# One-hot slot rows per choice, a later place for the weighted sums, stacks awaited by group, and PSUM banks dealt 4 to 2

**Trace summary.** How to read it: one execution, slowest core, us unless ns; L and a number is a source line. 1 busy time by engine, 2 the same in 40 slices (tenths; PEclk the granted TensorE clock), 3 DMA queues, 4 the chain that set the end, 5 groups by cost and what they waited for, 6 DMA issues and landing times.

```text
span 1296.3 us, 21903 instructions
## 1 busy us (share of the span) xinstructions
PE 1062.8 (82%) x6620; PEld 674.6 (52%) x6652; DVE 894.8 (69%) x2276; ACT 589.7 (45%) x1038; POOL 432.9 (33%) x586
## 2 busy tenths in 40 slices
PE   5899989999999989789787978528910898989987
PEld 3477767777777767534343433217800444434434
DVE  3778878886888689686777777651123887786733
ACT  3366746774675657034343434405400344444442
POOL 2055425433542545022222221427063122222310
PEclk9799999999999989689999998758955799999999
DMA  5000000000000003703020310014215021313000
GB/s 135 1 1 2 1 1 0 0 0 1 0 0 0 18 1 89 180 14 91 15 75 21 85 59 1 1 16 70 51 39 134 10 80 36 88 36 88 2 7 26
DMA packets 60789, 47.75 MB, mean 37 GB/s; under 512 B 14604, under 2 KB 57136, under 8 KB 60720
## 3 DMA queue, kind: packets, MB, share of 16 engines
q1 hardware_dynamic: 57744, 42.33, 12.5%
q0 software_dynamic: 2976, 4.61, 2.3%
HBM read 33.76 MB, written 12.58 MB: 36 GB/s over the span
## 4 chain that ended last, share of the span: by engine, by line
PE 58%; DVE 21%; issue 11%; DMA 3%; POOL 2%; SPq 2%; ACT 2%; DVEq 1%; POOLq 0%; ACTq 0%
PE values L919 9%; PE scores L881 9%; PE values L905 7%; PE work L843 7%; PE work L852 6%; PE scores L877 4%; DVE MX L1620 3%; PE values L1210 2%; PE scores L884 2%; PE work L1021 2%; DVE sums L1667 1%; PE work L854 1%; PE scores L882 1%; DMA W<-in_w 1%; DVE work L1612 1%
## 5 line engine op out<-in xcount | busy, mean ns | idle before, releaser
L748 POOL TENSOR_TENSOR PL<-full,PH 128x512 fp32r<-128x512 f32 x160 | 206.1, 1290 | 283.8 <-ACT PH L1344 283.6
L1368 ACT ACTIVATE PS<-scores 128x512 f32<-128x512 f32 x320 | 185.1, 597 | 229.6 <-PE scores L877 229.3
L759 POOL TENSOR_SCALAR_AFFINE_SELECT PS<-PS 128x256 f32<-128x256 f32 (+1 forms) x320 | 131.1, 414 | 396.1 <-ACT PS L1368 395.6
L1620 DVE TENSOR_REDUCE MX<-work 128x1 f32<-128x512 f32 (+2 forms) x384 | 179.3, 506 | 65.3 <-PE work L854 62.6
L852 PE MATMUL work<-KS,QS 72*128 72x512 bf16 (+3 forms) x512 | 146.2, 328 | 63.9 <-DMA KS<-k_pieces 42.8
L919 PE MATMUL values<-PS,VS 128*32 128x512 f32 (+3 forms) x1024 | 183.5, 465 | 7.4 <-POOL PS L759 7.2
L1343 ACT ACTIVATE full<-scores 128x512 f32<-128x512 f32 x160 | 95.5, 597 | 136.7 <-PE scores L884 78.4
L1612 DVE CUSTOM_DVE_ANT_0 work<-work,causal 128x128 f32<-128x128 f32 (+3 forms) x256 | 120.3, 506 | 37.4 <-PE work L852 36.3
L877 PE MATMUL scores<-QS,KS 108*128 108x512 bf16 (+3 forms) x512 | 129.3, 317 | 10.4 <-DVE QS L1644 6.0
L1667 DVE RECIPROCAL sums<-sums 128x128 f32<-128x128 f32 x128 | 120.8, 944 | 0.0
L852 PEld LDWEIGHTS work<-KS,QS 72*128 72x128 bf16 x512 | 53.0, 103 | 102.7 <-issue 49.3
(11 more groups left out here) (209 smaller groups left out, 2079.3 us busy)
## 6 DMA issues: line engine op xcount, KB each, us to landing
QS<-q_pieces SPq DMA_DIRECT2D x96, 96.0 KB
KS<-k_pieces SPq DMA_DIRECT2D x96, 96.0 KB
k_pieces<-piece SPq DMA_DIRECT2D x40, 128.0 KB, 2.4
q_pieces<-piece SPq DMA_DIRECT2D x24, 128.0 KB, 2.4
W<-in_w SPq DMA_DIRECT2D x1, 2048.0 KB, 8.9
exp_out<-sums SPq DMA_DIRECT2D x8, 256.0 KB, 2.3
rows_home<-yT SPq DMA_DIRECT2D x4, 256.0 KB, 2.3
out<-X SPq DMA_DIRECT2D x4, 256.0 KB, 2.3
```

The costliest lines, as they stand in the source:

```text
L748: nc.gpsimd.tensor_tensor(PL[:, n % P_RING, :], full[:, n % FULL_RING, :], PH[:, n % P_RING, :].bitcast(F32), ALU.subtract).then_inc(s.low ...
L759: nc.gpsimd.affine_select(blocks, blocks, [[0, blocks.shape[1]], [1, P]], ALU.is_ge, nought, base=0, channel_multiplier=-1).then_inc(s.cau ...
L1368: nc.scalar.activation(PS[:, n % PS_RING, :], st[n % ST_BANKS][:, :], ACT.Exp, scale=HD_S ** -0.5).then_inc(s.probs.sem, 1)
L1620: last = v.tensor_reduce(MX[:, g % 2, i, h % GROUP:h % GROUP + 1], src[:, c:c + w], AX_X, ALU.max, negate=True)
```

**Starting point.**

- median of 3 executions: 1296.71 us (1293.71 to 1298.46)
- profiled execution: own time, span: 1298.02 us, 1296.3 us
- busy over the span: TensorE 82%, VectorE 69%, ScalarE 45%, GpSimd 33%
- TensorE, VectorE busy in 200 to 300 us (stage A): 98.2, 83.7 of 100 us
- TensorE, VectorE busy in 800 to 820 us (in B2): 10.8, 19.3 of 20 us
- TensorE, VectorE busy in 950 to 1000 us (before C): 4.8, 18.1 of 50 us
- TensorE, VectorE busy in 1050 to 1100 us (stage C): 44.7, 38.5 of 50 us

**Computes.**

```python
x = x + attn0(layernorm(x))               # latent kv, 16 heads of 64, causal softmax
# block in the place of the first ffn
x2 = h + attn(layernorm(h))               # 16 heads of 8, rotary, causal
flat = layernorm(x2).reshape(-1, d)
gates = softmax(flat @ Wgate)
_, top_inds = top_k(gates, 2)
mask = zeros((N, E), bool).at[arange(N)[:, None], top_inds].set(True)
pos = cumsum(mask.astype(int32), axis=0) * mask - 1
keep = (pos < capacity) & mask
exp_in = zeros((E, capacity, d)).at[e_flat, p_eff].set(flat[t_flat], mode='drop')
hmid = gelu(einsum('ecd,edf->ecf', exp_in, W1) + b1[:, None, :])
exp_out = einsum('ecf,efd->ecd', hmid, W2) + b2[:, None, :]
gate = gates[t_flat, e_flat] * keep[t_flat, e_flat]
moe = zeros((N, d)).at[t_flat].add(exp_out[e_flat, p_g] * gate[:, None])
# second layer
x = x + attn1(layernorm(x))               # 16 heads of 8, causal
x = x + ffn1(layernorm(x))                # silu-gated, int32 weights times 1/127
```

**Modification.** The place of a token is now reduced to one number per choice before the one-hot rows are made: 12 tiles x 2 choices x 128 places, for three sequences at once, in place of 4 x 8 x 128 for one sequence. The expert goes into the numbers that the one-hot row is multiplied with, so one product covers all experts (8 of them per sequence, 64 columns wide, for 32 with 8 columns). The table of place numbers is float32 and is loaded with the experts' weights, which wait for the end of the values of A. The token numbers of sequence 0 are found after B2 with those of 1 and 2. The weighted sums of sequence 1 stand behind the split of the queries and keys of C. The first maxima of B and C wait for the stacks of their own group of heads, not for all four. Of the eight PSUM banks one goes from the scores (3 to 2) to the work ring (3 to 4).

```diff
-CONSTS, TABLES = 3, 7
-FIRST_STEPS, LAST_STEPS = 50, 41
+CONSTS, TABLES = 3, 6
+FIRST_STEPS, LAST_STEPS = 51, 42
...
-ST_BANKS = 3
+ST_BANKS = 2
 PV_BANKS = 2
-WORK_BANKS = 3
+WORK_BANKS = 4
...
+LATER_GROUPS = range((AHEAD - 1) // GROUP_TILES + 1, GROUPS)
+
+
+def groups_at(m):
+
+    return [m // GROUP_TILES] if m % GROUP_TILES == 0 else []
...
-SPOT_STEPS, FIRST_IDS_STEP, HOME_STEP = (26, 30, 40), 36, 38
+HOME_STEP = 27
...
-LAST_ROUTING = ["ids1", "ids2", f"hT{B - 1}", "logits", "count", f"ids{B - 1}"]
+LAST_ROUTING = [*(f"ids{k}" for k in range(B - 1)), f"hT{B - 1}", "logits", "count", f"ids{B - 1}"]
...
-             ("spots", [P, 2, TILES, EXPERTS, P], BF16), ("over", [P, ROUTED, EXPERTS, SLOT_TILES + 1], F32),
-             ("tile_of", [P, ROUTED, EXPERTS, SLOT_TILES], F32), ("ids", [P, ROUTED, EXPERTS, 2, SLOT_TILES], BF16)])
+             ("spots", [P, B * TILES, CHOICES, P], BF16), ("iota", [P, P], F32),
+             ("ids", [P, CHOICES, ROUTED, EXPERTS, 2 * SLOT_TILES], BF16),
+             ("over", [P, CHOICES, ROUTED, SLOT_TILES + 1], F32), ("number", [P, CHOICES, ROUTED, 2, SLOT_TILES], F32),
+             ("inside", [P, CHOICES, ROUTED], F32), ("place", [P, CHOICES, ROUTED], F32),
+             ("fits", [P, CHOICES, ROUTED], F32), ("base", [P, CHOICES, ROUTED], F32)])
...
+            sp.wait_ge(A2.pv.sem, A2.pv.at(0, ST_TILES))
             for dst, src in ((bo[:, :], c_bo.to_broadcast([P, C])), (Wg[:, :], w_gate), (W1[:, :, :], w1.rearrange("e d f -> d e f")),
                              (b1s[:, :, :], b1.rearrange("p (e f) -> p e f", e=EXPERTS)),
-                             (W2[:, :, :], w2.rearrange("(a p) c -> p a c", p=P))):
+                             (W2[:, :, :], w2.rearrange("(a p) c -> p a c", p=P)), (iota[:, :], iota_d)):
...
+            def first_maxima(s, passes, before=None):
 
                 for m in range(AHEAD):
+                    if before is not None:
+                        before(m)
                     max_scores(s, 0, f"max{m}", m, passes)
...
-                for e in range(EXPERTS):
-                    to = work[s.work.bank(name)][:, e * 2 * SLOT_TILES:(e + 1) * 2 * SLOT_TILES]
-                    for i in range(TILES):
-                        t = batch * TILES + i if batch < B - 1 else i
-                        last = pe.matmul(to, spots[:, batch % 2, i, e, :], ids[:, t, e, :, :].rearrange("p a i -> p (a i)"),
-                                         start=i == 0, stop=i == TILES - 1)
+                to = work[s.work.bank(name)][:, 0:EXPERTS * 2 * SLOT_TILES]
+                pairs = [(c, i) for c in range(CHOICES) for i in range(TILES)]
+                for c, i in pairs:
+                    t = batch * TILES + i
+                    last = pe.matmul(to, spots[:, t, c, :], ids[:, c, t % ROUTED, :, :].rearrange("p e k -> p (e k)"),
+                                     start=(c, i) == pairs[0], stop=(c, i) == pairs[-1])
...
-                stacked(B0, 0, range(GROUPS))
-                first_maxima(B0, stacks)
+                first_maxima(B0, stacks, lambda m: stacked(B0, 0, groups_at(m)))
+                stacked(B0, 0, LATER_GROUPS)
...
-                if n == FIRST_IDS_STEP:
-                    sources_of(M0, M0, 0, 0)
...
-            for k in range(1, B - 1):
-                sources_of(M1, M0, k, k)
+            for k in range(B - 1):
+                sources_of(M1, M0, 0, k)
...
-                stacked(C0, 0, range(GROUPS))
-                first_maxima(C0, stacks)
+                first_maxima(C0, stacks, lambda m: stacked(C0, 0, groups_at(m)))
+                stacked(C0, 0, LATER_GROUPS)
...
             def slots(s, step, tiles, start):
 
                 s.work.wait_ready(dve, 0, "count")
                 count = bank(s, "count")[:, 0:tiles * EXPERTS].rearrange("p (i e) -> p i e", e=EXPERTS)
-                fits, slot, mine = lg[:, 0:tiles, :], rank[:, 0:tiles, :], maskf[:, 0:tiles, :]
-                ge, one, hi = over[:, 0:tiles], tile_of[:, 0:tiles], inside[:, 0:tiles, :]
-                v.tensor_tensor(mine, count, mine, ALU.mult)
-                v.tensor_scalar(fits, count, float(CAP), None, ALU.is_le)
-                v.scalar_tensor_tensor(slot, count, float(CAP), by_expert(1, tiles), ALU.min, ALU.add
-                                       ).then_inc(free(s, "count"), 1)
+                both, each = chosen[:, :, 0:tiles, :], some[:, :, 0:tiles, :]
+                at, ge, hi, num = place[:, :, 0:tiles], over[:, :, 0:tiles, :], inside[:, :, 0:tiles], number[:, :, 0:tiles]
+                shape = [P, CHOICES, tiles, SLOT_TILES]
+                v.tensor_tensor(each, both, twice(count), ALU.mult).then_inc(free(s, "count"), 1)
                 s.work.wait_copied(dve, 0, "count")
-                step(v.tensor_tensor(ge, expand(mine, SLOT_TILES + 1), table_row(starts, tiles), ALU.is_ge))
+                step(v.tensor_reduce(at, each, AX_X, ALU.add))
+                step(v.tensor_tensor(ge, at.rearrange("p c (i o) -> p c i o", o=1).to_broadcast(shape[:3] + [SLOT_TILES + 1]),
+                                     starts.rearrange("p (o u k) -> p o u k", o=1, u=1).to_broadcast(shape[:3] + [SLOT_TILES + 1]),
+                                     ALU.is_ge))
+                v.tensor_reduce(hi, ge[:, :, :, 1:SLOT_TILES], AX_X, ALU.add)
+                one = num[:, :, :, 1, :]
                 step(v.tensor_tensor(one, ge[:, :, :, 0:SLOT_TILES], ge[:, :, :, 1:], ALU.subtract))
-                v.tensor_scalar(ids[:, 0:tiles, :, 0, :], one, own_row, None, ALU.mult)
-                numbers = own_tile[:, start:start + tiles].rearrange("p (i o u) -> p i o u", o=1, u=1)
-                v.tensor_tensor(ids[:, 0:tiles, :, 1, :], one, numbers.to_broadcast([P, tiles, EXPERTS, SLOT_TILES]), ALU.mult)
-                step(v.tensor_reduce(place_of(tiles), ge[:, :, :, 1:SLOT_TILES], AX_X, ALU.add))
-                step(v.scalar_tensor_tensor(hi, place_of(tiles), -float(P), mine, ALU.mult, ALU.add))
-
-            def place_of(tiles):
-                return some[:, 0, 0:tiles, :]
-
-            def spots_of(s, step, batch, first):
-
-                v.tensor_tensor(spots[:, batch % 2], expand(inside[:, first:first + TILES, :], P), table_row(iota[:, :], TILES),
-                                ALU.is_equal).then_inc(s.spots.sem, 1)
+                v.scalar_tensor_tensor(hi, hi, -float(P), at, ALU.mult, ALU.add)
+                step(v.tensor_scalar(num[:, :, :, 0, :], one, own_row, None, ALU.mult))
+                for c in range(CHOICES):
+                    v.tensor_tensor(spots[:, start:start + tiles, c, :],
+                                    hi[:, c, :].rearrange("p (i o) -> p i o", o=1).to_broadcast([P, tiles, P]),
+                                    iota[:, :].rearrange("p (o k) -> p o k", o=1).to_broadcast([P, tiles, P]), ALU.is_equal)
+                    tile = own_tile[:, start:start + tiles].rearrange("p (i o) -> p i o", o=1)
+                    last = v.tensor_tensor(num[:, c, :, 1, :], num[:, c, :, 1, :], tile.to_broadcast([P, tiles, SLOT_TILES]),
+                                           ALU.mult)
+                step(last)
+                for c in range(CHOICES):
+                    wide = [P, tiles, EXPERTS, 2 * SLOT_TILES]
+                    last = v.tensor_tensor(
+                        ids[:, c, 0:tiles, :, :],
+                        chosen[:, c, 0:tiles, :].rearrange("p i (e o) -> p i e o", o=1).to_broadcast(wide),
+                        num[:, c].rearrange("p i a k -> p i (a k)").rearrange("p i (o k) -> p i o k", o=1).to_broadcast(wide),
+                        ALU.mult)
+                last.then_inc(s.spots.sem, 1)
...
             def homes(step, tiles, start):
 
                 both, each = chosen[:, :, 0:tiles, :], some[:, :, 0:tiles, :]
-                at, now = place[:, :, 0:tiles], slice(start, start + tiles)
-                step(v.tensor_tensor(each, both, twice(rank[:, 0:tiles, :]), ALU.mult))
-                step(v.tensor_reduce(at, each, AX_X, ALU.add))
-                v.tensor_copy(from_slot[:, :, now], at)
-                step(v.tensor_tensor(each, both, twice(lg[:, 0:tiles, :]), ALU.mult))
-                step(v.tensor_tensor(each, each, twice(gates[:, 0:tiles, :]), ALU.mult))
-                return v.tensor_reduce(weight[:, :, now], each, AX_X, ALU.add)
+                at, now, off, fit = place[:, :, 0:tiles], slice(start, start + tiles), base[:, :, 0:tiles], fits[:, :, 0:tiles]
+                rows = order[:, 1:2, :].rearrange("p a (o e) -> p a o e", o=1).to_broadcast([P, CHOICES, tiles, EXPERTS])
+                step(v.tensor_tensor(each, both, rows, ALU.mult))
+                step(v.tensor_reduce(off, each, AX_X, ALU.add))
+                v.scalar_tensor_tensor(from_slot[:, :, now], at, float(CAP), off, ALU.min, ALU.add)
+                v.tensor_scalar(fit, at, float(CAP), None, ALU.is_le)
+                step(v.tensor_tensor(each, both, twice(gates[:, 0:tiles, :]), ALU.mult))
```

(44 more changed lines are left out.)

**Predicted.** The prediction saw four places, each with another limit: VectorE and GpSimd's corners, bare routing, last gather, weights' load. Gains 2.5 + 3.5 + 3 + 9.5 + 2 - 0.5 = 20 us gave 1277 us, range 1264 to 1288.

**Effect.** The kernel now needs 2.7% less time.

The changed kernel takes 1263.32 us (median of 4, 1256.07 to 1265.25) against 1297.59 us: a ratio of 0.9731 with a 95% interval of 0.9687 to 0.9775, so 34 us less. The forecast was 1277 us, 20 us less, with a range of 1264 to 1288; the direction was right, the gain 14 us larger.

What follows compares the result with a forecast made beforehand.

Steps and rivals of the forecast that it cites:

- some 2 us in B and C: In B and C: the fourth work bank should give some 2 us.
- the prediction had 18: All terms but the fourth work bank: 2.5 + 3.5 + 3 + 9.5 - 0.5 us.
- The strongest way to be slower: Two score banks: TensorE waits for ScalarE, 0.12 us at 320 small tiles, 38 us, about 1315 us; slower overall 0.04.
- the full stretch of VectorE: Last sequence of B, 800 to 820 us: VectorE busy 19.3 of 20 us; cheaper one-hot operations gain 2.5 us.
- GpSimd's causal corners: Last sequence of B: two corners last 4.43 us together beside the third one-hot operation, TensorE waits; 3.5 us gained.
- The routing behind B: After B, the fourth sequence's routing before the fetches: shorter one-hot operations and fewer products gain 3 us.
- the forecast of 9.5 us: Before C: queries' split no longer waits for sequence 1's sum; last gather and sum hold VectorE to about 992 us.
- 0.5 us lost to one more load: Start of B: the chain hangs on the weights' load, so groups give nothing; one more load costs 0.5 us.

**Why the direction was right and the gain too small.**

**The main cause of the gain is the fourth work bank**, which the prediction put at "some 2 us in B and C". The kernel before with the banks dealt 4 to 2 and nothing else took 1278.3 us against 1299.1 beside it: 20.7 us. In the changed kernel, taking this one bank away (three work banks, two score banks) costs 20 us: 0.9886 of the kernel before, against 0.9731. All other parts together, with the banks left at three and three, gave 14.3 us, where the prediction had 18. So the step that failed is the 2 us of the fourth bank, a size and not a mechanism: the prediction named the ring and gave its worth without a row. TensorE's waits for VectorE's maxima were there to be read. Over the whole span of the kernel before its matmuls waited 34.7 us for a bank of which a maximum was still to be taken; with the banks dealt 4 to 2 alone, 4.2 us. In two sequences of C before (120 us) weight loads waited 6.0 us for such a bank in front of the maxima and 2.0 us in front of the queries' and keys' products. With the change 1.0 us is left and the stretch is 114.5 us; with three and three put back the waits are there again, 6.0 us in 4 waits. VectorE is busy 77% of that stretch (92.8 of 120 us), but its work comes in bursts (norms, splits of queries and keys) that stand ahead of the maxima; a deeper ring lets TensorE run on through a burst. The Trainium skill ("Perfetto Trace Analysis", section "Matmuls") says that independent groups of matmuls should rotate through different PSUM banks so that one group's evacuation overlaps the next group's matmuls. The trace agrees: with three banks in rotation the waits were 34.7 us, with four 4.2 us, and the kernel took 1.6% less.

**The score bank was free.** The strongest way to be slower was that TensorE would wait for ScalarE with two score banks, at 38 us. With three work banks and two score banks the kernel took 1284.5 us (0.9886 of the kernel before), with three and three 1284.7 us (0.9874): no price. Matmuls of the kernel before waited 0.4 us for ScalarE to free a score bank, in the whole span. Weight loads for scores waited far longer, 14.1 us in two sequences of C before and 15.9 us after, and that cost nothing.

**The last sequence of B** was put at 2.5 us for the full stretch of VectorE and 3.5 us for GpSimd's causal corners, 6 us. With the banks left as they were it became 7.4 us shorter (87.6 to 80.2 us), so the sum was near; its split was not, and that is luck. The prediction counted one of the three one-hot operations as holding corners. The other two had held them as well, for 3.48 and 5.88 us:

```profile
811.05 3.48 POOL L759 TENSOR_SCALAR_AFFINE_SELECT PS<-PS 128x256 f32<-128x256 f32 x1 [1.06 <-ACT PS L1368]
...
818.86 5.88 POOL L759 TENSOR_SCALAR_AFFINE_SELECT PS<-PS 128x128 f32<-128x128 f32 x3 [2.07 <-ACT PS L1368]
```

TensorE's matmuls waited 6.1 us for corners in this sequence before, and 0.2 us with the change and the banks left as they were: 5.9 us, most of the 7.4. That such an operation costs time through GpSimd was tried by itself: one operation of 4,096 elements put back at the old place of the third one, where VectorE had time to spare, held a corner for 3.88 us, and the sequence was 2.3 us longer than with the change, in one execution and where like kernels differ by up to 1.7 us. The Trainium skill ("SBUF — State Buffer", section "Who interferes with whom") says that a VectorE instruction with two SBUF inputs contends with a GpSimd instruction that reads SBUF, and that the port pair they share is an exclusive lock. The trace agrees: the corner started 0.7 us behind the 4.41 us operation and ended 0.15 us behind its end.

**The routing behind B** was put at 3 us, and measured 3.2 us: from the residual sum to the token numbers 22.7 us before, 19.5 after.

**Ahead of C** the forecast of 9.5 us became 6.1 us (61.3 to 55.2 us). The limit was named rightly, the last gather and its sum; its size was wrong. The prediction gave the last gather 2.6 us to land, the time that the gather of sequence 1 took; its rows then give 10.7 us (from 1002.56 back to 986.92 + 2.6 + 2.3), of which it counted 9.5. The last gather lands under the stacks' reads: its sum started 6.9 us after its issue in the kernel before and 7.25 us after it with the change. These 4.6 us more are what lies between 10.7 and 6.1. The part credited with this gain was wrong too: the split of the queries, 8.7 us earlier, bought nothing. With the weighted sum put back ahead of it the first maxima came 54.1 us after the first gather, not later than with the change. What let them start earlier is, by what is left, that the stacks are awaited by group: the kernel before with only the banks dealt anew took 60.3 us here. The prediction spoke of the groups only for B, and no run undid them alone. That the gathers are the limit was shown by moving the two last sums behind the first maxima: these then started 13.2 us earlier and the kernel took 1247.2 us (0.9602 of the kernel before).

**At the start of B** the prediction expected nothing from the groups and 0.5 us lost to one more load. The chain runs through that added load. The last load on the chain landed 2.1 to 2.2 us after the end of A in the two kernels without the added one, and 2.3 to 3.3 us after it in the six with it: 0.1 to 1.2 us later, so the 0.5 us was of the right size. From the end of A to the first residual sum of B it was 69.8 us before and 70.0 us with the change and the banks at three and three: no gain from the groups is seen there.

**What to carry to other kernels.**

Before a ring of buffers is called deep enough, sum the waits of its producer for its consumer over the whole span: an engine that is 77% busy can still hold another up if its work comes in bursts. On TensorE sum the waits of the matmuls and not those of the weight loads: by the weight loads of two sequences of C the score ring looked the shorter one (14.1 us against 8.0), by the matmuls of the span it was the work ring (34.7 us against 0.4), and the runs bear out the matmuls. Give a bank from a ring whose waits are not for buffers to one whose waits are; here that was two numbers and 20.7 us. Where a transfer is the limit, take its landing from the very transfer, under the traffic that it meets, and before crediting one of two changes to the same stretch, undo one of them alone.

**What was not expected of the hardware.**

An indirect gather of 64 KB landed 2.6 us after its issue when the DMA engines moved 37 to 75 GB/s. The last one, under the stacks' reads (172 GB/s over the core from 986 to 994.5 us before), was followed by its sum 5.2 to 7.2 us after its issue in the seven kernels in which VectorE waits for it. A causal corner on GpSimd of 0.3 to 0.4 us lasted until about the end of the VectorE operation that it met, whether that read bfloat16 (two corners of 4.43 us beside 4.46 us) or float32 (1.58 us beside 1.74 us). And the granted clock over the last 50 us of the same experts' matmuls was 1.00 in five kernels and 0.98 to 0.99 in three. In these it stayed at 0.50, the level of 1.2 GHz, for some us more of the experts' first products, after 15 us in which TensorE was busy for 2.4 to 2.8 us. With the routing equally short, the time from the last residual sum of B to the first gather was 97.6 to 97.7 us in these three and 94.5 to 94.7 us in the other three with the change: 3 us of a gain that the clock hid.
